# First batch's preamble spread differently over the engines, maxima transposed in two 64-row matmuls, k's rows loaded in one DMA per parity, all orders laid out anew

## The chip, the cores and the metric

One core of one Trainium2 chip runs the kernel. The metric is the device time of one execution in microseconds (us), as the median of several runs. The engines are PE (TensorE), VectorE (DVE in the profile), ScalarE (ACT), GpSimd (POOL) and SP, which here only issues DMAs.

## The reference

The kernel adds an attention block and a three-layer network with weights of +1 and -1 to its input. There are 16 batches of 256 tokens with 128 features, and 16 heads of 8 features.

```python
x = L0_attn_x                                  # (16, 256, 128)
xn = _layernorm(x)
q, k, v = (split_heads(einsum('bsh,oh->bso', xn, w) * s + b) for w, s, b in ...)
scores = einsum('bhqd,bhkd->bhqk', q, k) / sqrt(8)
ctx = einsum('bhqk,bhkd->bhqd', softmax(scores), v)
attn = einsum('bsh,oh->bso', ctx.reshape(B, S, H), w_o) * s_o + b_o
h = s0 * conn_dense(k0, concatenate([xn, -xn]))     # weights are +1 or -1 by a boolean
h = s1 * conn_dense(k1, relu(h) * 2)
h = s2 * conn_dense(k2, relu(h) * 2)
return x + attn + h
```

## The kernel before

The work goes head by head. Each pair (batch, head) is a slot; there are 256 of them, 16 to a batch. In slot s PE computes the scores of head s into one of two max banks (L968), VectorE takes their row maxima (`maxima`, L728), and 17 slots later (EXP_LAG) PE computes the same scores once more, transposed and with the maxima subtracted through three more contraction rows (L973), from which ScalarE forms the exponentials (L570). Contraction rows are q and k cut into 16-bit parts: q in three (`q_part`), k in two (`k_part`). They are laid out as 48 rows for each parity of the head number, in partitions 0 to 63 and 64 to 127, so that a matmul takes 64 rows of PE's array and two such matmuls, one in each half, run side by side. To get that layout, q and k are stored to scratch in DRAM (`store_q` L305, `store_k` L313) and loaded again, spread out and repeated (`load_k` L322, `load_q` L331: four DMAs of 96 KB each a batch). A batch's first score waits for all of these loads.

The maxima go a way of their own: GpSimd cuts them into three parts (`split_max`), PE transposes them (`maxima_to_rows`, L995; one transpose of 128x128 for each half of the heads, called maxT0 and maxT1), ScalarE copies them to bf16 (`copy_maxima`, L578) and SP writes them into the q rows (`store_max`, L346).

The rest is fitted between the slots: layer normalisation (VectorE's bn_stats L714 and bn_aggr L721, GpSimd `normalise`), the transpose of xn (`turn_x` L1002), the q and k projections in two phases (`project_qk`), v (`project_v`), layers 0 and 1 in 64-row matmuls (L1033, L1060), layer 2 (L1092), the context (`context`, L987, 32-column tiles, ctx0 and ctx1 with two phases each) and the output projection (L1101).

Each engine executes its instructions in the order in which they are written out. That order is set by hand: a table for each engine (`PE_AT`, `ACT_AT`, `DVE_AT`, `POOL_AT`, `SP_AT`) gives each kind of work a slot relative to its batch, and a second one (`PE_LATER` and so on) shifts it for single batches at the start and the end. `WARM` gives numbers of matmuls without a use (`keep_warm`, L1108) ahead of certain slots. Waits on semaphores keep the data right whatever the order.

Batch 0 has a preamble that is written out ahead of the slots. There VectorE normalises x in two operations (L864), PE transposes it, ScalarE scales and cuts k (`scale_k` L612, `cut_k_hi` L619) and q, VectorE computes the rests, SP stores and loads. GpSimd clears the two buffers of v_ext (L530) after its share of the normalisation.

```python
            for n in range(2):
                nc.gpsimd.memset(v_ext[n][:, :, :], 0.0).then_inc(v_zeroed, 1)
...
            split_xT(nc.vector, dve, 0)
            split_k(nc.vector, dve, 0)
            first_layer_weights()
            rest_q(nc.vector, dve, 0)
            token_stats(1)
            split_q(nc.vector, dve, 0)
```

## Time and profile before

| | |
|---|---|
| time, median of 3 runs | 293.72 us (293.46 to 294.35) |
| span of the profiled execution | 293.6 us |
| PE busy | 281.2 us (96%) |
| VectorE busy | 246.1 us (84%) |
| ScalarE busy | 219.4 us (75%) |
| GpSimd busy | 151.5 us (52%) |
| share of PE in the chain of waits | 86% |
| DMA | 23.97 MB, mean 82 GB/s |

The profile shows one execution. The profiled execution's time is its span, 293.6 us from the first to the last instruction, beside the 293.72 us of the timed runs. Busy shares are averages over a start, sixteen batches and an end, so a stage has to be looked at by its own stretch. The chain of waits goes back from the last instruction, at each step to what released it.

### The profile page before, as it was taken

How to read it: one execution, taken by the hardware profiler on the slowest of the kernel's cores; microseconds unless marked ns; L12 is line 12 of the kernel's file. 1: busy time of each engine (PE TensorE's matmuls, PEld its weight loads, DVE VectorE, ACT ScalarE, POOL GpSimd, SP SyncE). 2: the span in 40 equal slices, each digit the busy share in tenths (PEclk: the TensorE clock that was granted, in tenths of full speed). 3: DMA queues.
4: the chain of work that ended last, by engine and by line, in shares of the span. 5: the costliest groups of instructions: out<-in, count | busy, mean ns of one | idle time of the engine just before them, and what ended most of it. 6: DMA issues, size and time to landing. Idle time of an engine off the chain costs nothing.

```text
span 293.6 us, 10723 instructions
## 1 busy us (share of the span) xinstructions
PE 281.2 (96%) x4016; PEld 194.0 (66%) x4016; DVE 246.1 (84%) x495; ACT 219.4 (75%) x456; POOL 151.5 (52%) x376
## 2 busy tenths in 40 slices
PE   5989999999999999999999999999999999999894
PEld 5767675757686767767675858676776767576342
DVE  4554979898989899999989898989999998999422
ACT  2342359879798888889798888888888988877870
POOL 6045464574838292847466573827483756322211
PEclk9999999999999999999999999999999999999987
DMA  5033413131424233242413141423314141310001
GB/s 134 16 116 102 130 39 107 54 102 59 120 59 116 80 93 104 72 124 58 129 47 119 43 134 63 116 80 94 118 40 137 43 121 54 103 58 5 23 20 36
DMA packets 27396, 23.97 MB, mean 82 GB/s; under 512 B 4674, under 2 KB 24146, under 8 KB 27346
## 3 DMA queue, kind: packets, MB, share of 16 engines
q1 hardware_dynamic: 27346, 23.29, 26.9%
q8 instruction: 33, 0.54, 0.7%
q14 instruction: 17, 0.14, 0.2%
HBM read 15.47 MB, written 7.34 MB: 78 GB/s over the span
## 4 chain that ended last, share of the span: by engine, by line
PE 86%; DVE 4%; SPq 2%; DMA 2%; POOL 2%; ACT 2%; issue 1%; POOLq 0%; DVEq 0%; ACTq 0%
PE work L987 21%; PE work L1060 18%; PE max_bank L968 13%; PE exp_bank L973 9%; PE work L1092 5%; PE work L1033 4%; PE work L1101 3%; PE work L1017 3%; PE work L1024 3%; PE work L1013 2%; PE work L995 2%; PE work L1002 1%; DMA q_rows<-q_scratch 1%; DVE neg_max L728 1%; PE max_bank L1108 1%
## 5 line engine op out<-in xcount | busy, mean ns | idle before, releaser
L728 DVE TENSOR_REDUCE neg_max<-max_bank 128x2 f32<-128x512 f32 x256 | 167.9, 677 | 21.9 <-PE max_bank L968 18.5
L570 ACT ACTIVATE probs<-exp_bank 128x512 f32<-128x512 f32 x256 | 145.4, 597 | 27.5 <-PE exp_bank L973 22.9
L968 PE MATMUL max_bank<-k_rows,q_rows 48*128 48x256 f16 x512 | 88.4, 271 | 0.9 <-DMA q_rows<-q_scratch 0.5
L973 PE MATMUL exp_bank<-q_rows,k_rows 51*128 51x256 bf16 x512 | 87.6, 271 | 1.3 <-ACT probs L570 1.2
L987 PE MATMUL work<-probs,v_ext 128*32 128x256 f32 x1024 | 66.5, 390 | 0.2
L1060 PE MATMUL work<-r_hi,w 64*128 64x256 f16 x512 | 60.0, 270 | 0.1
L1060 PE MATMUL work<-r_lo,w 64*128 64x256 f16 x512 | 59.7, 268 | 0.0
L968 PEld LDWEIGHTS max_bank<-k_rows,q_rows 48*128 48x128 bf16 x512 | 40.1, 94 | 24.2 <-DVE neg_max L728 11.6
L973 PEld LDWEIGHTS exp_bank<-q_rows,k_rows 51*128 51x128 f16 x512 | 39.6, 94 | 9.5 <-ACT probs L570 3.3
L987 PEld LDWEIGHTS work<-probs,v_ext 128*32 128x32 f32 x1024 | 29.2, 111 | 24.6 <-issue 11.3
L755 DVE SCALAR_TENSOR_TENSOR r_lo<-work,r_hi 128x512 f16<-128x512 f32 x64 | 43.2, 678 | 0.2 <-ACT r_hi L623 0.2
L623 ACT ACTIVATE r_hi<-work 128x512 f16<-128x512 f32 x64 | 36.8, 601 | 8.1 <-PE work L1060 4.9
L450 POOL CAST max_part<-neg_max 128x16 bf16<-128x16 f32 x32 | 6.3, 198 | 49.0 <-DVE neg_max L728 49.0
L1060 PEld LDWEIGHTS work<-r_hi,w 64*128 64x128 f16 x512 | 25.3, 93 | 5.1 <-PE work L1060 0.3
L1060 PEld LDWEIGHTS work<-r_lo,w 64*128 64x128 f16 x512 | 25.4, 94 | 2.8
L405 POOL TENSOR_TENSOR xT_lo<-xT,xT_hi 128x256 f16<-128x256 f32 x15 | 10.1, 672 | 31.7 <-ACT xT_hi L588 31.7
L736 DVE STREAM_TRANSPOSE turned<-work 128x256 f32<-128x256 f32 x32 | 14.3, 445 | 10.8 <-PE work L987 10.7
L468 POOL TENSOR_TENSOR ctxn<-turned,rden 128x128 f32<-128x128 f32 x32 | 12.4, 410 | 20.2 <-DVE rden L744 20.2
L487 POOL TENSOR_TENSOR xres<-xin,bo_all 128x256 f32<-128x256 f32 x16 | 11.8, 737 | 9.5 <-DVE bo_all L855 9.5
L1033 PE MATMUL work<-xT_hi,w 64*128 64x256 f16 x128 | 16.0, 272 | 0.3 <-DVE w L834 0.2
L1092 PE MATMUL work<-w,r_hi 128*128 128x128 f16 x128 | 16.0, 219 | 0.0
L1092 PE MATMUL work<-w,r_lo 128*128 128x128 f16 x128 | 16.0, 219 | 0.0
(107 smaller groups left out, 426.7 us busy)
## 6 DMA issues: line engine op xcount, KB each, us to landing
k_rows<-k_scratch SPq DMA_DIRECT2D x64, 96.0 KB
q_rows<-q_scratch SPq DMA_DIRECT2D x64, 96.0 KB
q_scratch<-q_part SPq DMA_DIRECT2D x16, 192.0 KB, 2.1
xin<-x SPq DMA_DIRECT2D x16, 128.0 KB, 2.3
k_scratch<-k_part SPq DMA_DIRECT2D x16, 128.0 KB, 1.8
out<-outs SPq DMA_DIRECT2D x16, 128.0 KB, 2.0
q_rows<-max_rows SPq DMA_DIRECT2D x64, 6.0 KB
w_sb<-w SPq DMA_DIRECT2D x1, 256.0 KB, 2.6
```

The source lines that it names most:

```text
L468: last = nc.gpsimd.tensor_tensor(ctxn[:, :, half, :, :], both[:, :, :, 0:DH], rden[:, half, :, :].unsqueeze(3).to_broadcast([P, SEQ // TUR ...
L570: nc.scalar.activation(probs[h // HALF][:, h % HALF, :, :].rearrange("p k q -> p (k q)"), exp_bank[h % 2][:, :], ACT.Exp, scale=EXP_SCALE) ...
L623: nc.scalar.activation(dst[:, 2 * k:2 * k + 2, :].rearrange("p m t -> p (m t)"), bank[:, :], ACT.Relu).then_inc(ready, 1)
L728: nc.vector.tensor_reduce(out=neg_max[:, h // HALF, h % HALF // 2, h % 2, :], in_=max_bank[h % 2][:, :].rearrange("p (q k) -> p q k", q=TT ...
L736: nc.vector.transpose(turned[:, half, :, :].rearrange("p b c -> p (b c)"), psum(f"ctx{half}")[:, 0:SEQ]).then_inc(ctx_turned, 1)
L755: nc.vector.scalar_tensor_tensor(out=lo[:, 2 * k:2 * k + 2, :].rearrange("p m t -> p (m t)"), in0=bank[:, :], scalar=0.0, in1=hi[:, 2 * k: ...
L968: last = mm(max_bank[h % 2][:, t * SEQ:(t + 1) * SEQ], q[:, t * P:(t + 1) * P], k, start=True, stop=True)
L973: last = mm(exp_bank[h % 2][:, t * SEQ:(t + 1) * SEQ], k[:, t * P:(t + 1) * P], q, start=True, stop=True)
L987: last = mm(bank[VC * j:VC * (j + 1), 0:SEQ], v[:, first:first + VC], probs[half][:, h, kt, :], start=g == kt == 0, stop=g == 1 and kt == ...
L1033: yield mm(bank[:, m * SEQ:(m + 1) * SEQ], w0[rows, c:c + P], part[b % 3][rows, :], start=first and m == n == 0, stop=not first and n == 1 ...
L1060: yield mm(bank[:, (m % 2) * SEQ:(m % 2 + 1) * SEQ], w1[rows, kk, m * P:(m + 1) * P], part[rows, kk, :], start=first and kk == n == 0, sto ...
L1092: last = mm(bank[:, t * HID:(t + 1) * HID], part[:, kk, t * P:(t + 1) * P], w2[:, kk, :], start=kk == n == 0, stop=kk == FB - 1 and n == 1)
```

## The change

The diff has five parts.

- Preamble. Of the two clears of v_ext, one goes to VectorE ahead of the first statistics, the other waits on GpSimd until k of batch 0 is cut. k of batch 0 is scaled and cast on VectorE (`scale_first_k`, `cast_k`) instead of ScalarE; `first_layer_weights` moves behind `split_q`. SP loads the rows of ones for two of the three buffers ahead of the stores. The q rows of batch 0 are loaded half by SP and half by ScalarE's queue. The layer-1, q and k matmuls near the first score are placed elsewhere by the tables.
- Maxima. `maxima_to_rows` becomes two phases, each a matmul of 64 rows against a 64x64 identity, into an f32 bank, with a semaphore between them.
- k rows. `load_k` issues one DMA of 48 rows for each parity instead of two of 24. The scratch layout and the order of the weight columns follow.
- Fewer warm matmuls: 14 for 16, 4 for 8, and `WARM`.
- All orders. The tables count tenths of a slot (`STEPS`), and within a slot the work is sorted by them.

```diff
-PE_AT = {"l1_0": -1, "l0_1": -8, "o": 60, "l0_0": -9, "xT": -20, "ctx0_0": 24, "qk_0": -19, "l1_1": 0, "ctx0_1": 26, "l1_3": 4,
-         "maxT1": 19, "ctx1_0": 38, "qk_1": -18, "ctx1_1": 38, "l2": 12, "l1_2": 2, "maxT0": 10, "v": 10}
-ACT_AT = {"r0a": -8, "max1": 20, "r0b": -8, "q": -16, "max0": 10, "k": -18, "r1b": 6, "v": 10, "ffn": 13, "r1a": 4, "xT": -21}
...
-WARM = {-9: 28, 0: 10, 4: 5, 7: 9, 10: 9, 12: 5}
+STEPS = 10
...
+PE_AT = {"l1_0": -2, "l0_1": -73, "o": 599, "l0_0": -87, "xT": -198, "ctx0_0": 258, "qk_0": -188, "l1_1": 16,
+         "ctx0_1": 258, "l1_3": 42, "maxT1_0": 195, "maxT1_1": 200, "ctx1_0": 382, "qk_1": -172, "ctx1_1": 388,
+         "l2": 124, "l1_2": 21, "maxT0_0": 107, "maxT0_1": 111, "v": 113}
+ACT_AT = {"r0a": -79, "max1": 193, "r0b": -75, "q": -158, "max0": 97, "k": -165, "r1b": 51, "v": 107, "ffn": 125,
+          "r1a": 49, "xT": -202}
...
+PE_LATER = {("l1_0", 0): 18, ("l1_0", 1): -1, ("l1_0", 2): -8, ("l1_0", 14): -3, ("l1_0", 15): -7, ("l0_1", 0): -298,
...
+WARM = {-9: 14, 0: 4, 4: 5, 7: 6, 10: 6, 12: 5}
...
 def due(table, later, s):
-    return [(work, b) for work in table for b in range(BATCH) if slot_of(table, later, work, b) == s]
+    places = sorted((place_of(table, later, work, b), n, b, work)
+                    for n, work in enumerate(table) for b in range(BATCH))
+    return [(work, b) for place, _, b, work in places if place // STEPS == s]
...
-            for par, part in itertools.product(range(2), range(KPARTS)):
-                src = k_scratch[b % 2, part, par * DH:(par + 1) * DH].rearrange("d e t -> d (e t)")
-                eng.dma_start(k_rows[b % 3][part_rows(par, part), :],
-                              src.unsqueeze(1).to_broadcast([DH, QPARTS, COLS])).then_inc(rows_loaded[b % 3], 16)
+            for par in range(2):
+                src = k_scratch[b % 2, :, :, par].rearrange("p d e t -> (p d) (e t)")
+                eng.dma_start(k_rows[b % 3][par * TILE:par * TILE + ROWS, :],
+                              src.unsqueeze(1).to_broadcast([KPARTS * DH, QPARTS, COLS])).then_inc(rows_loaded[b % 3], 16)
...
+        def load_q(eng, b, parities=range(2)):
...
             load_x(0)
             load_weights()
             load_x(1)
+            sp.wait_ge(ones_ready, 3)
+            load_ones(0)
+            load_ones(1)
             store_k(sp, 0)
             store_q(sp, 0)
             load_k(sp, 0)
-            load_q(sp, 0)
-            sp.wait_ge(ones_ready, 3)
-            for n in range(3):
-                for par in range(2):
...
+            load_q(sp, 0, (1,))
+            load_ones(2)
...
             variance_root(0, 1)
-            for n in range(2):
-                nc.gpsimd.memset(v_ext[n][:, :, :], 0.0).then_inc(v_zeroed, 1)
+            pool.wait_ge(k_lo_ready, 1)
+            nc.gpsimd.memset(v_ext[1][:, :, :], 0.0).then_inc(v_zeroed, 1)
...
-                src = psum(f"maxT{half}")[:, :].bitcast(bf16)
-                nc.scalar.activation(max_rows[half][:, :], src[0:2 * HROWS, 0:P], ACT.Copy
+                nc.scalar.activation(max_rows[half][:, :], psum(f"maxT{half}")[0:2 * HROWS, 0:P], ACT.Copy
                                      ).then_inc(max_rows_ready, 1)
...
             act.wait_ge(rows_scale_ready, 2)
-            scale_k(0)
-            cut_k_hi(0)
             scale_q(0)
             cut_q_hi(0)
             cut_q_mid(0)
             second_layer_weights(1)
+            load_q(act, 0, (0,))
...
+            def scale_first_k():
+
+                dve.wait_ge(k_psum, 1)
+                dve.wait_ge(rows_scale_ready, 2)
+                nc.vector.tensor_scalar(qk[:, 1, :], psum("k")[:, 0:SEQ], rows_scale[:, 1:2], k_bias[:, 1:2],
+                                        ALU.mult, ALU.add).then_inc(k_scaled, 1)
...
             nc.vector.memset(max_part[:, :, :], 0.0).then_inc(max_part_zeroed, 1)
+            nc.vector.memset(v_ext[0][:, :, :], 0.0).then_inc(v_zeroed, 1)
             token_stats(0)
...
             split_xT(nc.vector, dve, 0)
+            scale_first_k()
+            cast_k(nc.vector, dve, 0)
             split_k(nc.vector, dve, 0)
-            first_layer_weights()
             rest_q(nc.vector, dve, 0)
             token_stats(1)
             split_q(nc.vector, dve, 0)
+            first_layer_weights()
...
-            def maxima_to_rows(b, half):
-
-                pe.wait_ge(max_parts_ready, 2 * b + half + 1)
-                bank = take_bank(f"maxT{half}", b)[:, :].bitcast(bf16)
-                nc.tensor.transpose(bank[:, 0:P], max_part[:, half, :], ident16[:, :]).then_inc(maxT_psum, 1)
+            def maxima_to_rows(b, half, phase):
+
+                if phase == 0:
+                    pe.wait_ge(max_parts_ready, 2 * b + half + 1)
+                    bank, rows, done = take_bank(f"maxT{half}", b), LO, maxT_halved
+                else:
+                    pe.wait_ge(maxT_halved, 2 * b + half + 1)
+                    bank, rows, done = psum(f"maxT{half}"), HI, maxT_psum
+                mm(bank[:, rows], max_part[rows, half, :], ident16[rows, rows], start=True, stop=True).then_inc(done, 1)
...
-            keep_warm(16)
+            keep_warm(14)
...
             turn_x(0)
-            keep_warm(8)
+            keep_warm(4)
```

## Rows read from the trace of the kernel before

**Rows 1.** Busy us by stretch: PE, PEld, DVE, ACT, POOL; clock, DMA share, GB/s.

```profile
24.80:39.50 14.70, 13.82 (x154) 9.98 (x155) 12.72 (x24) 4.54 (x11) 6.72 (x15) 1.00 0.35 100
39.50:54.60 15.10, 14.35 (x216) 9.43 (x210) 13.72 (x26) 12.47 (x27) 8.82 (x23) 1.00 0.30 87
149.50:165.40 15.90, 15.90 (x250) 11.11 (x246) 14.78 (x30) 13.49 (x29) 9.51 (x23) 1.00 0.31 91
```

**Rows 2.** Timeline, start: start us, us, engine, line, operation, count [idle before].

```profile
0.83 0.17 DVE L858 MEMSET max_part<- 128x128 uint32 x1 [0.83 <-PEq L1192]
3.00 0.49 DVE L714 BATCH_NORM_STATS2 stats<-xin 128x6 f32<-128x128 f32 x2 [2.00 <-DMA xin<-x]
4.78 2.33 POOL L530 MEMSET v_ext<- 128x1312 f32 x2
4.87 2.38 DVE L864 TENSOR_SCALAR xn<-xin,meanvar,rstd 128x128 f32<-128x128 f32 x2 [1.10 <-POOL rstd L498]
5.52 0.42 PE L1115 MATMUL exp_bank<-ones_col,wk_abs 128*128 128x1 f32 x2
7.31 0.69 PE L1002 MATMUL work<-ident,xn 128*128 128x128 f32 x2 [1.37 <-DVE xn L864]
7.79 1.91 PE L1108 MATMUL max_bank<-ident 128*128 128x128 f32 x8
12.03 0.56 ACT L612 ACTIVATE qk<-work,k_bias,rows_scale 128x256 f32<-128x256 f32 x1 [3.34 <-PE work L1017]
13.08 0.43 DVE L428 TENSOR_TENSOR k_part<-qk,k_part 128x256 f16<-128x256 f32 x1 [3.23 <-ACT k_part L619]
13.42 0.68 DVE L831 TENSOR_TENSOR w0d<-k_sb 128x512 f16<-128x512 uint8 x1
```

**Rows 3.** Timeline, SP's issues for batch 0 and the first score matmuls.

```profile
15.82 0.36 SPq L305 DMA_DIRECT2D q_scratch<-q_part  x1
16.23 2.98 SPq L322 DMA_DIRECT2D k_rows<-k_scratch  x4
19.26 2.74 SPq L331 DMA_DIRECT2D q_rows<-q_scratch  x4
24.77 0.40 PE L968 MATMUL max_bank<-k_rows,q_rows 48*128 48x256 f16 x4
```

**Rows 4.** DMA issues, us to landing: 0 to 27 us, whole run.

```profile
q_scratch<-q_part SPq DMA_DIRECT2D x1, 192.0 KB, 3.4
q_scratch<-q_part SPq DMA_DIRECT2D x16, 192.0 KB, 2.1
```

**Rows 5.** Chain of waits in a steady batch: start us, us, what.

```profile
148.77 0.88 PE work L1060 x16
...
152.29 0.16 PE work L995
152.45 0.21 PE max_bank L968
152.67 0.11 PE max_bank L968
...
154.09 1.86 PE work L987 x32
...
158.94 1.00 PE work L987 x16
159.94 0.16 PE work L995
160.11 0.50 PE work L1024 x4
...
161.15 0.64 PE work L1101 x4
...
164.66 0.88 PE work L1060 x16
```

**Rows 6.** Chain of waits, its end.

```profile
284.40 3.35 PE work L987 x32
```

More of the change, by code:

```diff
@@ new lines @@
+DVE_AT = {"back": 539, "outs": 594, "r1b": 70, "stats": -324, "r1a": 51, "r0b": -58, "meanvar": -291, "turned0": 269,
+          "r0a": -68, "rden": 402, "turned1": 386}
+POOL_AT = {"q_rest": 213, "split0": 475, "q_mid": 233, "q_lo": 303, "q_hi": 210, "ctxn": 829, "split1": 520,
+           "y": 595, "k_lo": 227, "norm": 146, "xT_lo": 303, "k_hi": 209, "xres": 216}
+SP_AT = {"k_store": 446, "q_store": 446, "out": 1214, "x": 159, "max1": 666, "rows": 494, "max0": 665}
+PE_LATER = {("l1_0", 0): 18, ("l1_0", 1): -1, ("l1_0", 2): -8, ("l1_0", 14): -3, ("l1_0", 15): -7, ("l0_1", 0): -298,
[20 rows of a table added]
@@ L93, with place_of @@
         "o": 1, "l2": 3}
-FIRST_FILL = {"ctx0": "ctx0_0", "ctx1": "ctx1_0", "l0a": "l0_0", "l0b": "l0_0", "l1a": "l1_0", "l1b": "l1_0", "q": "qk_0", "k": "qk_0"}
-def slot_of(table, later, work, b):
-    return HEADS * b + table[work] + later.get((work, b), 0)
+FIRST_FILL = {"ctx0": "ctx0_0", "ctx1": "ctx1_0", "l0a": "l0_0", "l0b": "l0_0", "l1a": "l1_0", "l1b": "l1_0", "q": "qk_0", "k": "qk_0",
+              "maxT0": "maxT0_0", "maxT1": "maxT1_0"}
+def place_of(table, later, work, b):
+    return STEPS * HEADS * b + table[work] + later.get((work, b), 0)
 def due(table, later, s):
-    return [(work, b) for work in table for b in range(BATCH) if slot_of(table, later, work, b) == s]
+    places = sorted((place_of(table, later, work, b), n, b, work)
+                    for n, work in enumerate(table) for b in range(BATCH))
+    return [(work, b) for place, _, b, work in places if place // STEPS == s]
 def head_in(s):
@@ L922, in place @@
                 early = b == 0 and work in EARLY
-                return (early and EARLY.index(work) - 1000 or slot_of(PE_AT, PE_LATER, work, b), list(PE_AT).index(work))
+                return (early and EARLY.index(work) - 10000 or place_of(PE_AT, PE_LATER, work, b), list(PE_AT).index(work))
             FILLS = [sorted((place(work, b), work, b) for work in BANK if BANK[work] == n for b in range(BATCH))
@@ L1164, with by_dim_parity_head @@
     from concourse.bass_utils import run_bass_kernel_spmd
-    def by_parity_dim_head(a):
+    def by_dim_parity_head(a):
         a = np.asarray(a)
-        return np.moveaxis(a.reshape(a.shape[:-1] + (HALF, 2, DH)), -3, -1).reshape(a.shape)
+        return np.moveaxis(a.reshape(a.shape[:-1] + (HALF, 2, DH)), (-1, -2), (-3, -2)).reshape(a.shape)
     def by_tile_group(a):
```

121 lines of the change are left out of this document (64 added, 57 removed), and 33 rows, old and new, of tables (ACT_LATER, PE_LATER).

## Prediction

> **What bounds the kernel now.** I read the busy table by stretches first [rows 1]. In a steady batch (149.5 to 165.4 us) PE is busy all of 15.90 us, VectorE 14.78, ScalarE 13.49: PE is the bound, VectorE follows 1.1 us behind. The chain of waits says the same: it runs through PE alone, and the same layer-1 piece comes at 148.77 and 164.66 [rows 5], so a batch costs 15.89 us. In batch 0 (24.8 to 39.5) PE is busy 13.82 of 14.70 and VectorE 12.72, neither full; part of PE's time there is keep_warm. Then the timeline of the start [rows 2, 3]: the first score matmul begins at 24.77 us. Last the end, a fixed chain behind the last context matmuls [rows 6].
>
> So three sums: when the first score starts, what batch 0 then takes, what a steady batch costs PE. They are made against the profiled execution, whose span is 293.6 us; the three timed runs have a median of 293.72, so next to nothing lies around the span and I use 293.6.
>
> **The start, up to the stores.** Before, GpSimd clears both v_ext buffers from 4.78 on, for 2.33 us, and VectorE's two normalising operations, which start at 4.87, take 2.38 us for two tiles of 128x128; bn_stats reads the same two tiles in 0.49 [rows 2]. I read the 1.9 us between them as waiting on those clears; nothing else runs there. The change moves one clear to VectorE, ahead of the first load's landing, the other behind split_k. I take 0.5 for the normalisation (bounds 0.5 and 2.4). PE is held by the column sum of w_k until 5.52+0.42=5.9, so the x transpose moves from 7.31 to 5.9: -1.4. Behind it keep_warm goes from 8 to 4, and 8 took 1.91: -0.95. The projections follow at once and k can be scaled at 9.7, not 12.03 [rows 2].
>
> The clear on VectorE takes at most 1312/128 of the 0.17 us of the small clear ahead of it, 1.7 us from 1.0 on: done by 2.7, before bn_stats starts at 3.00 [rows 2]. If GpSimd's clears of the same moment held it up, all would shift by up to 1.1.
>
> From there VectorE does in one row: scale k, cast k, split k, rest of q, stats of batch 1, split q. The first two are not shown on VectorE; the nearest rows are ScalarE's 0.56 for scaling and VectorE's 0.43 for a 128x256 subtraction [rows 2]: 0.3 to 0.6 each; I take 0.45. The others are 0.43, 0.43, 0.49 and 0.43: in all 2.7. q is complete at 12.4 and its store starts at 12.45, not 15.82 [rows 3]. Of that gain of 3.4, 1.4 is the normalisation, 0.95 the warm matmuls, and 1.0 the shorter row, in which first_layer_weights (0.68 and what follows it) no longer stands. What that postpones has cover: w0 is ready at about 13.5, and layer 0 has until the first score.
>
> The remaining clear now starts when split_k ends, beside the rest of q. What one normalising operation suffered bounds it: 1.2 us on q's path [rows 2], against nothing. The Trainium skill, "SBUF — State Buffer", section "Who interferes with whom", says that a VectorE operation with two SBUF inputs contends with a GpSimd one that reads SBUF, not with one that only writes. By that the clear would cost the subtraction nothing; by the row's bound the sum would lose 1.2. I take nothing, because the operations that suffered had one tensor input and these have two.
>
> **The start, from the store to the first score.** q's first store took 3.4 us to land, the median of all is 2.1 [rows 4]: it lands at 14.55 to 15.85. k's loads are issued meanwhile, two instead of four. The four took 2.98 us to issue [rows 3], so two take 0.75 to 1.5, or 3.0 if twice the rows cost twice; they fit in, or overhang by half a microsecond. Then SP and ScalarE each issue two q loads, 1.4 us (2.74 for four, [rows 3]; ScalarE's own price is not in the trace: I take the same, double at the worst). The load on ScalarE waits for the store to land, and behind it stand relu 0 and the copy of xT of batch 1; VectorE's r_lo and the q, k projections of batch 1 wait for these, with about 2 us of slack. Issue ends at 15.95 to 17.25. Before, issue ended at 19.26+2.74=22.00 and the first score began 2.77 later [rows 3]. So 18.7 to 20.0; I take 19.4. The transpose of xT of batch 1 is placed just ahead of the first score; its chain (output bias, residual, normalise on GpSimd) hangs on VectorE's row and moves up with it, to about 18, so it is not last. Gain at the first score: 5.4 (bounds 3.5 and 6.1). Four of the six ones rows move to SP's idle time ahead of the stores.
>
> **Batch 0 gives some back.** Two layer-1 phases, 0.88 each [rows 5], and the q, k projections of batch 1, about as long as one, now come after the first scores: +2.6 of PE work; six fewer warm matmuls inside the batch and one change of tile shape less: -0.85. 13.82+1.75=15.6 against 14.70: +0.9. Net gain when batch 1 starts: 4.5 (bounds 2.5 and 5.5). In batch 1 PE is idle 0.75 of 15.10 [rows 1], partly for row loads, of which there are now two fewer to issue: -0.3 (0 to -0.7).
>
> **A steady batch** [rows 5]. A maxima transpose is one 128-row matmul of 0.16. One stands in a stream of 64-row matmuls, and the score pair behind it takes 0.21 instead of 0.11. Such an exit of 0.10 is paid five times a batch now, four times after: -0.10. Both old transposes go: -0.32. The two halves of context 0 come together: back to back two take 1.86, alone 1.00 each: -0.14. v moves from behind context 0 to ahead of o, and xT and l2 now form a place of their own. Leading such a place costs 0.14 (o, leading, 0.64; v, following, 0.50, the same four matmuls): +0.14. Against that stand four 64-row halves with 64 columns each. None is in the trace; a pair of 256 columns takes 0.11, so 0.03 to 0.06 each: +0.12 to +0.24. The second half also waits for the first to finish, with one score pair between. Sum -0.42+0.18=-0.24 a batch, bounds -0.05 and -0.4. VectorE still has 0.8 us of air. Over the 13 batches 2 to 14: -3.1 (bounds -0.7 and -5.2).
>
> **The end.** Same work, same chain. The last 32 context matmuls take 3.35 us there [rows 6] against 1.86 in a steady batch [rows 5]: they run at the lower of the two clock levels. Whether they still do, after a new order of batch 14's contexts, the trace can't tell: I take -0.4, bounds +1 and -1.5.
>
> Sum: 293.6 - 4.5 - 0.3 - 3.1 - 0.4 = 285.3.
>
> **Rivals.**
> 1. The steady batch does not shorten. VectorE at 14.78 of 15.90 [rows 1] is near, and the pair of context 0 blocks scores for 1.86 at once. Against it: the pair of context 1 does so already, in a batch in which PE never idles. Only start and batch 1 are gained: 293.6-4.8=288.8.
> 2. Slower. ScalarE executes in order, and its copy of maximum 0 is placed two slots ahead of the second half of the transpose that it waits for. It stands idle through context 0 and two score slots, up to 2.4 us a batch; it is busy 13.49 of 15.90 [rows 1], so just that much is free. Beyond 2.4 each 0.1 costs 1.3 over 13 batches; from 2.8 on the start's gain is gone. At 3.1: 293.6-4.8+9.1=297.9. Against it: it comes late to that place, behind two relus.
> 3. The lower clock at the start, for 32 fewer warm matmuls. At the lower level PE takes 3.35/1.86=1.8 times as long [rows 5, 6]; 5 us of score and layer work so done cost 4: 289.3.
> 4. The change doesn't do what it says: the normalisation was not slowed by the clears. Then 1.4 of the start goes: 286.7.
>
> **How the numbers follow.** Forecast 0.62, rival 1 0.16, rival 2 0.05, rival 3 0.09, rival 4 0.08. A change under 0.3% (0.9 us) can't be told from none. Slower: rival 2 and a bit, 0.06; within: the poor ends of rivals 1 and 3, 0.04; faster 0.90. Range: the forecast's bounds (start -1/+2, steady -2.1/+2.4, end -1.1/+1.4), not all at their ends at once, give 282 to 288.5; to take in rivals 1 and 3 I go to 289.5.
>
> **What would show it.** The two normalising operations under 0.3 us each; q's first store near 12.5; the first score near 19.4; one batch's layer-1 piece 15.6 to 15.7 behind the last one's; no idle PE ahead of exponent scores. A first score after 21.3, or a distance of 15.9, would make the sum wrong; a distance above 16.2 with ScalarE named as the releaser would be rival 2.

## The result: two microseconds faster, and the profile after

| | before | changed |
|---|---|---|
| time, median of 20 runs | 294.26 us (292.13 to 297.81) | 292.51 us (289.92 to 294.68) |
| ratio, 95% interval | | 0.9932 (0.9911 to 0.9953) |
| span of the profiled execution | 293.6 us | 289.9 us |

By the ratio the change gains 2.0 us, 0.7%; the medians lie 1.75 us apart. The ratio is taken over the fast runs alone, the medians over all 20. The forecast was 285.3 us with a range of 282 to 289.5, so it was wrong. In every run of the changed kernel the time is 1.8 to 1.9 us above the span (291.67 for the profiled one), and in the runs of the kernel before that were timed beside the experiments 1.8 to 2.0. So the profiled execution of the kernel before took about 295.4 us, 1.1 more than its median, and that of the changed kernel 0.8 less than its own. This is why the two spans lie 3.7 us apart.

Where the time went is seen from the first score of each batch (timeline, the line of `scores`; us from the start of the span). The time from one batch's first score to the next one's is called the batch's distance below. The two columns on the right are experiments, below.

| first score of | before | changed | preamble alone | k first |
|---|---|---|---|---|
| batch 0 | 24.8 | 19.1 | 22.1 | 19.2 |
| batch 1 | 39.6 | 34.9 | 36.9 | 35.0 |
| batch 2 | 54.6 | 48.9 | 51.2 | 48.9 |
| batch 15 | 259.7 | 257.7 | 257.1 | 255.1 |
| end | 293.6 | 289.9 | 290.8 | 287.3 |

The changed kernel is 5.6 us ahead at batch 0 and 5.7 at batch 2. At batch 15 it is only 2.0 ahead, and the end gains another 1.7. So batches 2 to 14 lost 3.7 us, where the forecast had them gain 3.1.

Line numbers are each kernel's own. In the changed one L1021 is the score matmul, L1026 the exponential score, L1115 layer 1, L1040 the context, L1052 a half transpose, L770 a maximum, L620 an exponential and L627 the copy of the maxima. The start, which answers to [rows 2, 3], in the changed kernel's timeline (start us, us, engine, line, operation):

```profile
1.22 1.15 DVE L908 MEMSET v_ext<- 128x1312 f32 x1 [0.22 <-issue]
4.93 0.60 DVE L914 TENSOR_SCALAR xn<-xin,meanvar,rstd 128x128 f32<-128x128 f32 x2 [1.10 <-POOL rstd L548]
8.62 0.54 DVE L861 TENSOR_SCALAR qk<-work,rows_scale,k_bias 128x256 f32<-128x256 f32 x1 [0.41 <-PE work L1072]
9.87 0.42 DVE L483 TENSOR_TENSOR q_rest<-qk,q_part 128x256 f32<-128x256 f32 x1
10.01 1.20 POOL L580 MEMSET v_ext<- 128x1312 f32 x1 [5.11 <-DVE k_part L478]
10.77 0.43 DVE L488 TENSOR_TENSOR q_part<-q_rest,q_part 128x256 bf16<-128x256 f32 x1
11.28 0.36 SPq L351 DMA_DIRECT2D q_scratch<-q_part  x1
11.89 1.29 SPq L368 DMA_DIRECT2D k_rows<-k_scratch  x2
13.34 1.43 SPq L377 DMA_DIRECT2D q_rows<-q_scratch  x2
13.34 2.24 ACTq L377 DMA_DIRECT2D q_rows<-q_scratch  x2
19.14 0.40 PE L1021 MATMUL max_bank<-k_rows,q_rows 48*128 48x256 f16 x4 [1.20 <-DMA q_rows<-q_scratch]
```

Busy time by stretch in the changed kernel (columns as in [rows 1]): batch 0, batch 1 and a steady batch. The steady one is as long as before, and PE is busy in all of it.

```profile
19.14:34.90 15.76, 15.33 (x190) 11.54 (x191) 13.15 (x25) 5.64 (x12) 6.60 (x16) 1.00 0.28 82
34.90:48.90 14.00, 13.92 (x214) 9.82 (x211) 13.45 (x26) 12.43 (x27) 8.69 (x21) 1.00 0.35 94
178.10:194.00 15.90, 15.87 (x252) 11.44 (x248) 14.92 (x30) 13.11 (x29) 9.37 (x23) 1.00 0.32 91
```

Two kinds of loss stand behind that. The first is in single batches. Batch 3 has a distance of 17.51 us, batches 6, 7, 8 and 13 of 16.0 to 16.3. Among PE's waits 2.7 us are ended by q's row loads (us in total, times, longest):

```profile
PE max_bank L1021 <- DMA q_rows<-q_scratch: 2.7, 2, 1.5
```

Of these, 1.2 stand ahead of batch 0's first score and 1.5 ahead of batch 4's, which came at 82.03. SP's queue ahead of the latter shows why.

```profile
69.09 1.44 SPq L392 DMA_DIRECT2D q_rows<-max_rows  x2
71.04 0.37 SPq L359 DMA_DIRECT2D k_scratch<-k_part  x1
71.60 0.36 SPq L351 DMA_DIRECT2D q_scratch<-q_part  x1
72.06 2.08 SPq L385 DMA_DIRECT2D xin<-x  x1
74.98 1.26 SPq L368 DMA_DIRECT2D k_rows<-k_scratch  x2
76.33 2.83 SPq L377 DMA_DIRECT2D q_rows<-q_scratch  x4
```

k's store, issued at 71.04, landed at 74.96; the k loads wait for it, and the q loads stand behind them. The median landing of this store was 1.8 us before and is 2.6 now. The second loss is in every steady batch: its distance is 15.89, as before. The chain of waits there, to hold against [rows 5]:

```profile
181.13 0.08 PE work L1052
181.21 0.87 PE work L1115 x16
182.08 0.09 PE exp_bank L1026
182.19 0.09 PE exp_bank L1026
182.32 0.27 PE max_bank L1021
182.61 0.09 PE max_bank L1021
182.72 1.86 PE work L1040 x32
```

The half transposes (L1052) are as cheap as forecast, and the context comes in one piece of 1.86. But between the layer-1 piece and the context a score takes 0.27 instead of 0.11. In PE's timeline the eight score matmuls there, of slots 5 and 6, take 0.75 us from the first one's start to the context's; groups of eight in the kernel before take 0.44 to 0.54. This group is called the group at slot 6 below.

### The profile page after: what moved, and what is told of

Read it like the earlier page. It is cut to its first block, busy times and chain, and to the rows that moved or that the text cites. A ratio compares the mean times of both kernels' runs of the same rounds, so it can differ in the third digit from the quotient of the medians.

```text
span 289.9 us, 10692 instructions
## 1 busy us (share of the span) xinstructions
PE 274.2 (95%) x4016; PEld 192.6 (66%) x4016; DVE 248.2 (86%) x498; ACT 215.4 (74%) x454; POOL 149.1 (51%) x375
## 4 chain that ended last, share of the span: by engine, by line
PE 86%; DMA 5%; DVE 2%; issue 2%; SPq 2%; ACT 1%; ACTq 1%; POOL 0%; POOLq 0%
PE work L1040 19%; PE work L1115 19%; PE max_bank L1021 15%; PE exp_bank L1026 8%; PE work L1147 5%; PE work L1088 4%; PE work L1079 3%; PE work L1072 3%; DMA q_rows<-q_scratch 3%; PE work L1156 3%; PE work L1059 2%; PE work L1068 2%; PE max_bank L1163 1%; DMA k_scratch<-k_part 1%; PE work L1052 1%
## 5 line engine op out<-in xcount | busy, mean ns | idle before, releaser
L770 DVE TENSOR_REDUCE neg_max<-max_bank 128x2 f32<-128x512 f32 x256 | 169.2, 679 | 19.5 <-PE max_bank L1021 16.1
L620 ACT ACTIVATE probs<-exp_bank 128x512 f32<-128x512 f32 x256 | 148.5, 597 | 27.3 <-PE exp_bank L1026 25.3
L1021 PE MATMUL max_bank<-k_rows,q_rows 48*128 48x256 f16 x512 | 90.4, 271 | 4.4 <-DMA q_rows<-q_scratch 2.7
L1026 PE MATMUL exp_bank<-q_rows,k_rows 51*128 51x256 bf16 x512 | 90.8, 271 | 0.7 <-ACT probs L620 0.6
L1040 PE MATMUL work<-probs,v_ext 128*32 128x256 f32 x1024 | 62.7, 382 | 0.3 <-DVE turned L778 0.2
L1115 PE MATMUL work<-r_hi,w 64*128 64x256 f16 x512 | 60.6, 270 | 0.0
L1115 PE MATMUL work<-r_lo,w 64*128 64x256 f16 x512 | 60.2, 269 | 0.0
L1021 PEld LDWEIGHTS max_bank<-k_rows,q_rows 48*128 48x128 bf16 x512 | 39.1, 94 | 30.6 <-DVE neg_max L770 12.3
L1040 PEld LDWEIGHTS work<-probs,v_ext 128*32 128x32 f32 x1024 | 29.8, 109 | 23.5 <-issue 7.4
L1026 PEld LDWEIGHTS exp_bank<-q_rows,k_rows 51*128 51x128 f16 x512 | 37.7, 94 | 6.7 <-ACT probs L620 3.4
L1115 PEld LDWEIGHTS work<-r_hi,w 64*128 64x128 f16 x512 | 26.9, 93 | 3.9 <-ACT ffn L698 0.3
L1115 PEld LDWEIGHTS work<-r_lo,w 64*128 64x128 f16 x512 | 27.3, 94 | 2.0
L627 ACT ACTIVATE max_rows<-work 48x128 bf16<-48x128 f32 x32 | 8.5, 266 | 16.4 <-PE work L1052 16.4
L1088 PE MATMUL work<-xT_lo,w 64*128 64x256 f16 x128 | 15.7, 268 | 0.0
```

Of the source, the lines that this page charges most:

```text
L620: nc.scalar.activation(probs[h // HALF][:, h % HALF, :, :].rearrange("p k q -> p (k q)"), exp_bank[h % 2][:, :], ACT.Exp, scale=EXP_SCALE) ...
L770: nc.vector.tensor_reduce(out=neg_max[:, h // HALF, h % HALF // 2, h % 2, :], in_=max_bank[h % 2][:, :].rearrange("p (q k) -> p q k", q=TT ...
L1021: last = mm(max_bank[h % 2][:, t * SEQ:(t + 1) * SEQ], q[:, t * P:(t + 1) * P], k, start=True, stop=True)
L1026: last = mm(exp_bank[h % 2][:, t * SEQ:(t + 1) * SEQ], k[:, t * P:(t + 1) * P], q, start=True, stop=True)
L1040: last = mm(bank[VC * j:VC * (j + 1), 0:SEQ], v[:, first:first + VC], probs[half][:, h, kt, :], start=g == kt == 0, stop=g == 1 and kt == ...
L1088: yield mm(bank[:, m * SEQ:(m + 1) * SEQ], w0[rows, c:c + P], part[b % 3][rows, :], start=first and m == n == 0, stop=not first and n == 1 ...
```

## Experiments

All ratios are to the kernel before on the same chip, with 95% intervals. "After" in a diff is the changed kernel. A table's entry of 160 is one batch.

**The preamble alone (e8).** After, with all five tables, `WARM`, the transposes and the four k loads of the kernel before; of the fewer warm matmuls only those in the preamble are left.

```diff
-PE_AT = {"l1_0": -2, "l0_1": -73, "o": 599, ...
+PE_AT = {"l1_0": -10, "l0_1": -80, "o": 600, ...
```

> The preamble of the changed kernel (clears, k of batch 0 on VectorE, q rows on two queues, rows of ones first, fewer warm matmuls ahead of the slots) with all orders of the kernel before, in tenths, its 128-row transposes and its four k loads. Theory (the start is worth about 4.5 us and nothing else of the change gains): first score 19 to 20 (24.8 in the kernel before), distances as in the kernel before (15.89, the last 14.87), ratio 0.982 to 0.987, which is less than that of the whole change. Rival (an earlier start is given back in any order, since batch 1 then waits for x, its statistics and its row loads): ratio 0.992 to 0.998. Rival (the old order holds the layer-1 pieces ahead of the first score, so that it comes no sooner than 21): ratio 0.988 to 0.992.

0.9932 (0.9900 to 0.9964), median 292.05: as much as the whole change. Its first score comes at 22.1. So the rest of the change is worth nothing on balance: with it the first score comes 3 us sooner still, and that is given back. The gain at the first score, 2.7 against the profile of before, is also less than it looks: in the run with half maxima in the kernel before (e14, below), whose start is unchanged, the first score came at 23.2. That run also measured 0.5% faster than the kernel before although its batches 2 to 14 take 205.1 us in both, so a difference of half a per cent between two ratios shows little here.

**SP's old order (e1) and GpSimd's old order (e2)**, each in the changed kernel.

```diff
-SP_AT = {"k_store": 446, "q_store": 446, "out": 1214, "x": 159, "max1": 666, "rows": 494, "max0": 665}
+SP_AT = {"k_store": 210, "q_store": 290, "out": 1020, "x": -60, "max1": 580, "rows": 320, "max0": 480}
```

> The changed kernel with SP's order (its two tables) of the kernel before, in tenths of a slot; all else as changed. Theory 1 (SP's new order makes the row loads late: k's and q's stores stand behind both maxima stores and are issued in a bunch with out and the x load): PE's idle time ahead of the first scores that is ended by q's row loads, 2.7 us in the changed kernel, falls under 0.7; no batch distance over 16.1 from batch 2 to 14 (17.51, 16.26 and 16.22 in the changed kernel); the span 2 us shorter, ratio to the kernel before 0.986. Rival (GpSimd's late q_lo, not SP's order, makes q's store late): the waits stay, ratio 0.993 as for the whole change. Steady distance 15.89 by both.

> The changed kernel with GpSimd's order of the kernel before; all else as changed. In the changed order q_lo of the next batch stands behind y, in the old one two slots behind q_mid. If GpSimd's late q_lo is what makes the row loads late: the idle time ended by q's row loads falls under 0.7 us of 2.7, the span is 2 us shorter, ratio 0.986. If it is SP's order: the waits stay, ratio 0.991 to 0.995. If the two orders only fit together (another engine then waits for GpSimd, the context for ctxn or layer 0 for xT_lo): slower than the kernel before, with PE idle behind POOL.

e1: 1.0117 (1.0075 to 1.0159), slower than before, where the two theories had 0.986 and 0.993. One part of theory 1 held: the only wait for row loads that is left, 0.9 us, stands ahead of batch 0. But the steady distance is 16.45. Its SP queue has the store of the second maxima 1.7 us later than the changed kernel (149.96), behind k's store, out and x:

```profile
150.23 0.36 SPq L351 DMA_DIRECT2D k_scratch<-k_part  x1
150.64 0.46 SPq L391 DMA_DIRECT2D out<-outs  x1
151.20 0.43 SPq L377 DMA_DIRECT2D xin<-x  x1
151.68 1.47 SPq L384 DMA_DIRECT2D q_rows<-max_rows  x2
```

and in its chain of waits PE stops ahead of slot 9, whose exponential scores read those maxima:

```profile
153.62 0.46 PE work L1080 x8
154.08 0.37 issue
154.45 0.27 PE max_bank L1013
```

The profile does not name what ended this stop; that it was the maxima is read from the order of the issues. By that the new PE order needs the maxima first on SP, as the change has them. e2: 0.9866 (0.9828 to 0.9904), faster than the change. Its k is ready sooner, since k_lo stands ahead of q_rest. PE's waits for row loads are 1.7 us, 1.3 of them ahead of batch 0, and batches 2 to 14 take 207.3 us against 208.8. But k's store still lands after 2.4 to 3.2 us in most batches, and several still take 16.1 to 16.3.

**out behind q's store (e6)**, and **k cut and stored first (e9)**.

```diff
-SP_AT = {"k_store": 446, "q_store": 446, "out": 1214, "x": 159,
+SP_AT = {"k_store": 446, "q_store": 446, "out": 1260, "x": 159,
```

```diff
-POOL_AT = {... "k_lo": 227, ... "k_hi": 209,
+POOL_AT = {... "k_lo": 209, ... "k_hi": 208,
-SP_AT = {"k_store": 446, "q_store": 446, "out": 1214, "x": 159,
+SP_AT = {"k_store": 346, "q_store": 446, "out": 1146, "x": 179,
```

> The changed kernel, with SP's store of the output (out) placed behind the store of q instead of ahead of the store of k; all else as changed. Theory 1, mended (SP's old order as a whole made it worse, since the maxima of the second half then came late; but k's store, which the k and q loads wait for in turn, stands ready in GpSimd's record 1.8 us ahead of its issue): k's store issues 0.5 us sooner in the steady batches and takes 0.4 us to issue instead of 1.3, the row loads end 1 us sooner, PE's idle time ahead of the first scores ended by q's row loads falls from 2.7 to under 1, batches of 16.0 and more from batch 3 on get rare; ratio 0.985 to 0.989. Rival (the lateness comes with the landing of DMAs, not with their order): ratio 0.992 to 0.995. Steady distance 15.89 by both.

> The changed kernel, in which k of the next batch is finished first and stored first: on GpSimd k_lo stands directly behind k_hi (it stood behind q_hi, q_rest and xres), and on SP the steady batches go k's store, out, second half of the maxima, q's store, row loads, x (they went second half of the maxima, out, k's store, q's store, x, row loads); the two tables' entries for the first and last batches keep their places. Theory 1, mended again (the stores and the out and x transfers, 576 KB within some 2 us, share the DMA engines: k's store lands after 2.4 to 3.9 us where it took 1.85 in the kernel before, and every us of that goes straight to the row loads, which have under 1 us to spare): k's store lands after 1.9 to 2.1 us, k's loads are issued 2 us sooner relative to the batch, no idle time of PE ended by q's row loads from batch 5 on, distance 15.89 in each of batches 5 to 12; ratio 0.984 to 0.988. Rival (the late landings come anyhow, whatever stands next to them): waits stay, ratio 0.991 to 0.995. Rival (k's cut ahead of q's makes q's store late instead): waits stay, q's store issued later than 2 us behind the maxima's.

e6: 0.9891 (0.9855 to 0.9928), median 290.79. The idle time ended by row loads fell only to 2.4 us: batch 3 kept its stop of 1.6 (17.59). No other of the batches 3 to 13 took more than 16.05. e9: 0.9880 (0.9844 to 0.9916), median 290.03. Batches 3 to 12 take 15.84 to 15.89 each, batch 3 among them. Its SP queue in a steady batch:

```profile
146.48 0.37 SPq L336 DMA_DIRECT2D k_scratch<-k_part  x1
146.90 0.46 SPq L376 DMA_DIRECT2D out<-outs  x1
147.83 1.47 SPq L369 DMA_DIRECT2D q_rows<-max_rows  x2
149.93 0.37 SPq L328 DMA_DIRECT2D q_scratch<-q_part  x1
150.40 1.82 SPq L345 DMA_DIRECT2D k_rows<-k_scratch  x2
152.48 2.79 SPq L354 DMA_DIRECT2D q_rows<-q_scratch  x4
155.37 0.39 SPq L362 DMA_DIRECT2D xin<-x  x1
```

k's store stands 3.4 us ahead of q's and lands after 1.81 to 1.91 us. Batches 2 to 14 take 206.2 us, against 208.8 in the changed kernel: the late row loads cost 2.6 us. The run moves k's cut on GpSimd and its store on SP together; by e2, the cut alone does not bring the landings down. What made them late is not shared bandwidth alone, as the expectation had it. While the slow stores of batch 3 were under way the DMA engines were first full and then nearly idle for a microsecond (changed kernel, by stretch; the last two columns are the DMA share and GB/s):

```profile
72.00:73.00 1.00, 1.00 (x20) 0.59 (x20) 1.00 (x4) 0.97 (x2) 0.92 (x3) 1.00 0.97 257
73.00:73.50 0.50, 0.50 (x16) 0.30 (x12) 0.50 (x2) 0.50 (x3) 0.36 (x3) 1.00 0.41 116
73.50:74.50 1.00, 1.00 (x22) 0.42 (x16) 1.00 (x3) 0.60 (x2) 0.92 (x4) 1.00 0.06 9
```

SP was held for 2.08 us, from 72.06 on, in issuing the x load. That k's store lands on time when it is issued ahead of the bunch is shown by e9; what holds it inside the queue is open. The same edit carried on into batches 13 to 15 is e15:

> k cut and stored first, as above, now in the batches 13 to 15 too, where the row loads still came late once (1.2 us ahead of batch 14, distance 16.52). If the late k store is the cause there as well: that distance 15.9, ratio 0.983 to 0.987. If the end has another cause: 0.987 to 0.989 as before.

1.0159 (1.0112 to 1.0207). The distance ahead of batch 14, 16.52 in e9, fell to 15.88, so the late row loads were its cause as well. But counted from batch 13's first score, x of batch 15 was loaded 4 us later than in e9, and a store of maxima, now behind k's store, came 6 us later. Batch 14 took 23.67 us instead of 14.99, and that makes the ratio.

**The transposes: whole ones in the new order (e4), halves in the old (e12).**

```diff
-                mm(bank[:, rows], max_part[rows, half, :], ident16[rows, rows], start=True, stop=True).then_inc(done, 1)
+                if phase == 0:
+                    return
...
+                nc.tensor.transpose(bank[:, 0:P], max_part[:, half, :], ident16[:, :]).then_inc(maxT_psum, 1)
```

> The changed kernel with maxima_to_rows as before: one transpose of 128 rows at the place of the second half, nothing at the place of the first; all else as changed. By the chain of waits the two old transposes took 0.32 us a batch and the halves take 0.21; with the exits from the 64-row stream that return (0.1 each), 0.1 to 0.3 a batch more, over 14 batches 1.5 to 4 us: ratio 0.998 to 1.006. Rival (PE's work is not what holds the steady batch, VectorE is): distance within 0.05 of 15.89, ratio 0.992 to 0.995. Rival (the halves cost more than they save): faster, ratio under 0.990.

> The whole change in code (preamble, halves, one k load a parity) with all orders of the kernel before, in tenths of a slot; the two halves of a transpose stand next to each other there. Against the run with the preamble alone (0.993) it adds the halves and the k loads. Theory (the old order does not pay for its stores, and its k store lands in 1.85 us): no waits for row loads. If the halves save what the chain showed (0.11 us a batch) and the k loads cost nothing: distance 15.75 to 15.85, ratio 0.985 to 0.991. If halves next to each other stop PE (each waits for the one ahead): distance 15.95 to 16.1, ratio 0.996 to 1.003.

e4: 0.9955 (0.9922 to 0.9987); its quickest steady distances are 15.95. In its chain of waits the transposes take 0.33 us a batch against 0.21, and the group at slot 6 takes 0.57 instead of 0.75. So the halves themselves are worth 0.12 us a batch, close to their term; the distance shows 0.06 of it, because the changed kernel stops at slot 6 and e4 hardly does. e12, which is e8 with the halves and the two k loads of the change: 1.0235 (1.0171 to 1.0300), the distance 16.40. Two halves next to each other take 0.38 us, twice a batch, where the whole ones took 0.16 and 0.07 in PE's timeline. The second half waits for the first:

```profile
153.76 0.08 PE work L985
153.84 0.05 issue
153.88 0.20 PE work L985
```

With a score pair between the halves, as the change has them, this wait is covered. So the halves gain with the new order and cost time in the old one, where they stand next to each other.

**What holds the steady batch: VectorE's load (e3), spacing (e5, e7, e10, e11).** e3 halves r_lo; the others move layer-1 pieces and contexts between the scores.

```diff
-                nc.vector.scalar_tensor_tensor(out=lo[:, 2 * k:2 * k + 2, :], ...
+                n = TT * P if b < 3 else P
+                nc.vector.scalar_tensor_tensor(out=lo[:, 2 * k:2 * k + 2, 0:n], ...
```

```diff
-PE_AT = {"l1_0": -2, ... "l1_2": 21,
+PE_AT = {"l1_0": 9, ... "l1_2": 32,
```

```diff
-PE_AT = {... "l0_1": -73, "l0_0": -87, "l1_1": 16, "l1_3": 42, "ctx1_0": 382, "ctx1_1": 388, "l1_2": 21,
+PE_AT = {... "l0_1": -85, "l0_0": -95, "l1_1": 5, "l1_3": 35, "ctx1_0": 372, "ctx1_1": 378, "l1_2": 25,
```

> The changed kernel, in which VectorE computes r_lo from batch 3 on for half the columns only (128 of 256 tokens; the other half keeps what an earlier batch left): four operations a batch of about 0.67 us become about 0.4, VectorE has about 1.1 us less a batch, PE exactly the same work. Theory 2 (the steady batch stayed at 15.89 because VectorE's maxima are late next, where the scores of slots 5 and 6 stand back to back): steady distance 15.6 to 15.7, the wait for the maxima ahead of the scores nearly gone (12.3 us over 36 in the changed kernel, to under 4), span about 2 to 3 us shorter, ratio 0.983 to 0.987. Rival (PE's own work did not get less: the scores behind the halves cost what the rest saves): distance stays 15.85 to 15.9, ratio 0.992 to 0.994.

> The changed kernel, with two pieces of layer 1 placed elsewhere between the scores: the first behind the score of slot 0 (it stood ahead of it), the third behind that of slot 3 (it stood behind slot 2); same work. The run with half r_lo took load off VectorE and the distance stayed 15.89, so VectorE's load is not the cause. New theory: the score of slot 6 waits for the maximum of slot 4, because the pairs of slots 3, 4 and 5, 6 have one piece of layer 1 (0.88 us) between them and two maxima take 1.3 us; that stop is 0.21 us a batch (the group of 8 score matmuls there takes 0.75 us, elsewhere 0.44 to 0.54). With the pairs no longer next to each other: that group about 0.53, distance 15.68, span about 2 us shorter, ratio 0.984 to 0.988; waits for row loads may take some of it back. Rival (0.75 is what those matmuls cost behind layer 1 and ahead of the context, whatever the maxima do): distance 15.85 to 15.95, ratio 0.992 to 0.994.

> Both edits (layer-1 pieces spaced, out behind the store of q) in the changed kernel. If both theories hold: distance 15.68 in most batches, few waits for row loads, ratio 0.976 to 0.982. If only the spacing works, or the shorter batch runs into the row loads: 0.984 to 0.988. If neither: 0.992 to 0.994.

> The changed kernel with the pairs of scores spaced in another way: the first layer-1 piece stays ahead of slot 0 (in the run before, its place behind slot 0 brought a batch's first score 0.88 us closer to its row loads, which it then waited for); the second stands behind slot 0, the fourth behind slot 3, the second context behind slot 5, the two pieces of layer 0 behind slots 6 and 7. So no two neighbouring pairs of scores have only one piece between them. If the stop at slot 6 is the wait for a maximum: the 8-matmul group of 0.75 us goes, no other group of 8 over 0.55, PE's own sum for a batch 15.6 to 15.7; the distance is that, or 15.9 where the row loads come last; ratio 0.984 to 0.990. If the wait returns at other scores whatever the spacing: distance 15.85 to 16.0, ratio 0.991 to 0.996.

> Both: k cut and stored first, and the second spacing. If both theories hold: distance 15.6 to 15.7 in batches 5 to 12 with no wait for row loads, ratio 0.975 to 0.981, the fastest of all. If only the order of the stores matters: as that run alone, 0.984 to 0.988.

e3: 0.9873 (0.9830 to 0.9915), but the distance is 15.89 and the group at slot 6 is 0.75, so VectorE's load by r_lo alone does not hold the batch, and where this run's gain over the change comes from is not known. e5: 1.0088 (1.0038 to 1.0137), e7: 1.0076 (1.0034 to 1.0118). In e7 the group fell to 0.58, but another one, of slots 2 and 3, rose to 0.64, and PE waited 5 us for row loads, 1.1 of them ahead of batch 0: a first score 0.9 us sooner finds them late, so their slack is less than that. e10: 1.0243 (1.0193 to 1.0293), e11: 1.0257 (1.0205 to 1.0308), distance 16.32: the stop moved to slots 8 and 9 and grew to 1.05 us. So each spacing moved the stop, and none removed it.

**The stop itself: half maxima (e13 on k first, e14 on the kernel before), the copy on ScalarE moved (e16, e17), both (e18).**

```diff
+                n = SEQ if b < 3 else P
-                                        in_=max_bank[h % 2][:, :].rearrange("p (q k) -> p q k", q=TT),
+                                        in_=max_bank[h % 2][:, :].rearrange("p (q k) -> p q k", q=TT)[:, :, 0:n],
```

```diff
-ACT_AT = {"r0a": -79, "max1": 193,
+ACT_AT = {"r0a": -79, "max1": 204,
```

> The kernel with k cut and stored first (its row loads are in time, distance 15.89), in which VectorE takes the maxima from batch 3 on over half the keys (128 of each 256) only; nothing else differs, PE's work is the same. Taking load off VectorE's r_lo left 15.89, and two new spacings moved the stop or made it longer. If what holds the batch is the time of two maxima in a row at slot 6: the group of 8 scores there falls from 0.75 to 0.53 to 0.56, PE's sum for a batch to 15.6 to 15.7, which is the forecast's steady batch; ratio 0.978 to 0.983. If PE itself needs 15.89: distance 15.85 to 15.9 and the ratio of the run without this edit, 0.988.

> The kernel before, with the same edit (maxima over half the keys from batch 3 on). If the batch of the kernel before is held by PE's own work and only the changed order put a maximum on the path: distance 15.85 to 15.9 as without the edit, ratio 0.998 to 1.002. If VectorE held it there too: distance under 15.7, ratio under 0.992.

> k cut and stored first, and on ScalarE the copy of the second half of the maxima one exponential later (behind head 3's instead of ahead of it); nothing else differs. With half maxima VectorE was idle ahead of that score and the group of 8 still took 0.75 us, so the theory of VectorE has fallen. New theory: the exponential scores of slot 6 wait for the bank that ScalarE empties with head 3's exponential, and the changed order has put the copy (0.16 us of ScalarE's time) between head 2's and head 3's exponential; in the kernel before the two run in a row and the copy follows. Then the group falls from 0.75 to 0.56 to 0.62, distance 15.70 to 15.76 in batches 5 to 12, span 1.5 to 2 us shorter than with k first alone; ratio 0.980 to 0.984. Rival (the maxima come later by half a us and the scores of slot 9 then wait for them, as with SP's old order): the group falls, the pause moves to the layer-0 piece ahead of slot 9, distance 15.9 to 16.2. Rival (the stop has yet another cause): group 0.75, distance 15.89, ratio 0.988.

> The changed kernel with that one edit alone (the copy of the second maxima behind head 3's exponential). By the new theory the stop shrinks here too, by 0.15 to 0.19 us in each batch that does not wait for its row loads; but maxima, out and k's store then go out half a us later and the batch is shorter, so more batches wait for row loads: ratio 0.988 to 0.996, with more than 2.7 us of idle time ended by q's row loads. If the row loads don't care: 0.985 to 0.988.

> k cut and stored first, the copy of the second maxima behind head 3's exponential, and VectorE's maxima over half the keys from batch 3 on. With the copy moved the group of 8 scores fell from 0.75 to 0.69 only; the record shows ScalarE done with head 3's exponential, but VectorE's second maximum in a row ended just ahead of the score. Theory (two waits nearly tie at slot 6, ScalarE's first and VectorE's 0.06 us sooner, so that lifting either alone gives little): with both lifted the group falls to 0.53 to 0.58 and the distance to 15.65 to 15.72, which is the forecast's; ratio 0.975 to 0.984. If something third holds it: distance 15.80 to 15.82.

The first edit leaves out half the keys of each row maximum from batch 3 on. e13: 0.9853 (0.9805 to 0.9901), but the group stays at 0.75 and the distance at 15.89. e14: 0.9953 (0.9912 to 0.9994), distance 15.89: no such stop in the kernel before, where PE's own work holds the batch. In e13 VectorE was through early, and ScalarE was not. ScalarE's timeline in the changed kernel, ahead of the scores of 182.32:

```profile
180.95 0.60 ACT L620 ACTIVATE probs<-exp_bank 128x512 f32<-128x512 f32 x1 [0.41 <-PE exp_bank L1026]
181.44 0.26 ACT L627 ACTIVATE max_rows<-work 48x128 bf16<-48x128 f32 x1
181.60 0.58 ACT L620 ACTIVATE probs<-exp_bank 128x512 f32<-128x512 f32 x1
182.12 0.60 ACT L666 ACTIVATE r_hi<-work 128x512 f16<-128x512 f32 x1
```

and VectorE's:

```profile
180.91 2.11 DVE L770 TENSOR_REDUCE neg_max<-max_bank 128x2 f32<-128x512 f32 x3 [0.27 <-PE max_bank L1021]
```

The second exponential, which frees the bank that the next exponential score needs, ends at 181.60 + 0.58 = 182.18. It starts late by the copy of the maxima, which the changed order put ahead of it; in the kernel before the two exponentials run in a row and the copy follows:

```profile
152.36 1.09 ACT L570 ACTIVATE probs<-exp_bank 128x512 f32<-128x512 f32 x2 [0.23 <-PE exp_bank L973]
153.34 0.26 ACT L578 ACTIVATE max_rows<-work 48x128 bf16<-48x128 bf16 x1
```

VectorE's second maximum of the row of three ends at about the same moment, 180.91 + 2/3 of 2.11 = 182.3. e16 moved the copy: group 0.69, distance 15.82, ratio 0.9897 (0.9862 to 0.9933). e17, without k first: the same 15.82 where no row loads were waited for, 16.0 to 16.5 in six others, 17.5 in batch 3, 0.9890 (0.9833 to 0.9948). In e16 VectorE was last. e18, with both lifted: group 0.61, distance 15.74, ratio 0.9870 (0.9823 to 0.9916). So two waits nearly tied at slot 6, and lifting one showed the other. They cost 0.15 us a batch together. That leaves 15.74 against the forecast's 15.65. Of these 0.09, 0.07 are in the group (0.61 against 0.54), and what holds it there is open; the rest is mostly that the halves take 0.21 where the forecast took 0.18.

e16 measured no faster than e9 although its steady batches are shorter. Its batch 3 took 16.60, so that batches 2 to 14 took 206.2 us as in e9. And its profiled execution, and those of e2, e5, e11, e13 and e15, took 1.5 to 1.7 us more for batch 0 than others with the same PE order there: with the changed PE order PE ran its first score work at the lower clock level in 6 of 16 profiled executions. e16 by stretch (the granted clock is the third column from the right; 0.50 is the level of 1.2 GHz):

```profile
17.00:19.00 2.00, 0.85 (x8) 0.61 (x10) 0.42 (x1) 0.66 (x2) 0.67 (x1) 1.00 0.47 139
19.00:21.00 2.00, 2.00 (x22) 1.54 (x24) 1.61 (x4) 0.00 (x0) 0.00 (x0) 0.66 0.04 8
21.00:23.00 2.00, 2.00 (x18) 1.43 (x16) 0.22 (x2) 0.57 (x2) 0.00 (x0) 0.50 0.00 0
23.00:25.00 2.00, 2.00 (x31) 1.52 (x27) 1.31 (x3) 0.45 (x1) 1.81 (x4) 0.99 0.00 0
```

PE had been busy 0.85 of the 2 us ahead of it. The profiled execution of the changed kernel had 0.84 there and kept 1.00, so the idle time alone doesn't decide it. In the four profiled executions with the old PE order and the old `WARM` (before, e8, e12, e14) PE was busy 1.7 to 2.0 of the 2 us ahead of the first score, and the clock stayed at 1.00. No run was made with the warm matmuls put back into the new order.

The fastest kernels that do the whole work are e2 and e9, 0.987 and 0.988; their intervals overlap.

## Why the prediction was wrong, by its steps

- **The base.** That "next to nothing lies around the span" failed: 1.8 to 2.0 us lie around it in both kernels, and the profiled execution happened to be a long one. A forecast of 285.3 for the span stands for 287.1 of time. The forecast span against the profiled 289.9 is a miss of 4.6; the rest of the 7.2 lies here and in the spread of the executions.
- **Up to the stores**: right, and a little better. Normalisation 0.60 for 0.5, the x transpose at 5.59 for 5.9, k scaled at 8.62 for 9.7, q's store at 11.28 for 12.45. VectorE's clear took 1.15 and was done by 2.4. The other clear ran for 1.20 on GpSimd. The first 0.28 of it stood beside the rest of q, which took 0.42 as in the kernel before, and the subtraction at 10.77, all of it beside the clear, took 0.43, also as before. So the forecast's choice of nothing was right. The Trainium skill, "SBUF — State Buffer", section "Who interferes with whom", which it cited there, says that a VectorE operation with two SBUF inputs does not contend with a GpSimd one that only writes. The trace agrees with that, by these 0.42 and 0.43. Rival 4 is out: the normalisation took 2.38 us beside the clears and 0.60 without them.
- **Store to first score**: 19.14 for 19.4, but in part by luck. The store was issued 1.2 sooner than forecast and landed after 2.04, so the q loads were issued from 13.34 on, where the forecast had 14.55 at the best. ScalarE's two loads then took 2.24 to issue, where the forecast took 1.4, and the first score came 3.6 us behind the last issue instead of 2.8. The two misses cancel. Part of the gain was also the base: the kernel before started at 23.2 in another execution. That it reads 24.8 in the profiled one was taken as its start.
- **Batch 0**: +0.95 for +0.9 at full clock. **Batch 1**: -1.05 for -0.3, past its bound of -0.7.
- **A steady batch**: this is the step that failed. The forecast was -0.24 us a batch; measured is 0.00. Its sum for the moved pieces was nearly right in the chain of waits (transposes 0.32 to 0.21, contexts -0.14, the xT piece +0.15), and the exits of 0.21 fell from five to four as it said. But it took PE's work for the whole of the batch and asked only of VectorE whether it had air. ScalarE's new order put a copy between two exponentials, so that two engines came late together at slot 6: a score there takes 0.27 behind a stop of 0.03, where others take 0.11. With both lifted the distance is 15.74, without 15.89.
- **What had no term.** "All orders laid out anew" was costed for PE only. SP's new order put k's store behind the second maxima in a bunch of five or six issues, and the row loads behind it had under 0.9 us of slack. That is 2.6 us by e9, in batches 3, 6 and later, and 0.6 more in batch 13 by e15. Between the forecast's -3.1 and the measured +3.7 in batches 2 to 14 lie 6.8 us. Of them 3.2 are these row loads, and about 0.15 x 13 = 2.0 the two waits at slot 6. Another 0.4 are longer distances of batches 2 and 14 in e9; these batches have places of their own in the tables, and no run shows a cause. The last 1.2 is the 0.09 a batch that e18 leaves.
- **The end**: -1.7 for -0.4, a little past its bound of -1.5. PE's granted clock from the last batch's first score on is 0.95, where before it was 0.92. The last 32 context matmuls, at the lower clock level before, take 1.97 us instead of 3.35 (line below). But in e4, which has the changed orders, the end took 34.0 us at a clock of 0.92, so this part may be luck of the execution.
- **Rivals.** Rival 1 had the outcome (15.89) but not the cause: VectorE alone is ruled out by e3 and e13. Rival 2's wait is there (ScalarE idles 16 us in all ahead of the copies), yet hidden; what hurt was where the copy stands, not what it waits for. Rival 3 happens in some executions and costs 1.5 to 1.7 us, not 4; how many of the 20 timed runs it hit is not known. The range had no room for a steady batch unchanged together with row loads late.

The end's line in the changed kernel's chain of waits, to hold against [rows 6]:

```profile
282.12 1.97 PE work L1040 x32
```

## What to carry to other kernels

Cost a new order on every queue, SP's too: for each DMA that others wait for, count what is issued shortly ahead of it and how much slack the last load of the batch has. A PE that is busy throughout does not mean that removed matmuls shorten the batch: look for the two engines that free the banks of the next matmul, and try them together, since lifting one of two nearly tied waits shows little (0.00 and 0.07 us here, both together 0.15). And compare starts and ends over several executions before a difference of one or two microseconds is called a term.

## What the runs showed of the hardware that was not expected

- A store of 128 KB (k's) that lands in about 1.85 us in the kernel before mostly took 2.4 to 3.9 us in a bunch of five or six issues (changed kernel), and the issue of single DMAs in such bunches took 1.1 to 2.1 us instead of about 0.4. In one such bunch the DMA engines' share was 0.06 for a microsecond while stores were still to land.
- A 64-row matmul that waits for the 64-row matmul just ahead of it made a pair of 0.38 us (e12); with one score pair between them the two take 0.10 to 0.11 in the chain of waits (changed kernel).
- The first score work ran at the full or at the lower clock from one execution to the next (6 of 16 at the lower), also after nearly the same 0.84 and 0.85 us of work in the 2 us ahead.
